# Grouped attention on eight cores: the division by the softmax row sums moved from the probabilities to the outputs

## The diff under test

The exponentials are not divided by their row sums any more before they are turned: TensorE turns them as soon as they are there, and GpSimd's four multiplications per group are gone. VectorE takes the inverses of all four heads at once, at the end of a step, and transposes them in blocks of 32 x 32 (`row_inv` is padded to 32 columns, zeroed once). Four small DMAs store the turned inverses in a row of 512 numbers in DRAM, and one DMA reads that row back into all 128 partitions (`inv_all`). VectorE multiplies the outputs in PSUM by it into SBUF (`o_scaled`, in the place of `yT`), ScalarE copies the high part from there, and VectorE subtracts it to get the low part, which in a middle step now comes after the low parts of the next group's keys and queries. `WO_DVE_LAST` is 2 like `WO_DVE`, so the split of the output weights' low parts is as before.

```diff
--- before.py
+++ after.py
@@ -136,6 +136,12 @@
...
 
+        def wo_dve(p):
+            return WO_DVE_LAST if p == LAST else WO_DVE
+
+        def wo_pool_before(p):
+            return (QPG - WO_DVE) * p
+
         def wq_pieces(g):
...
@@ -188,6 +194,8 @@
...
         oT_lo = sb("oT_lo", [P, QPG, SEQ], F32R)
+        inv_all = sb("inv_all", [P, QPG * SEQ])
+        o_scaled = yT[:, :, :].rearrange("p c s -> p (c s)")
         term_a = sb("term_a", [P, QPG + 1, DIM])
...
@@ -208,7 +216,8 @@
...
         row_sum = sb("row_sum", [P, 2, QPG])
-        row_inv = sb("row_inv", [P, 2, QPG])
+        row_inv = sb("row_inv", [P, 2, SQUARE])
+        inv_turned = sb("inv_turned", [P, 2, SQUARE])
         ints_sb = sb("ints_sb", [P, CC + 2], I32)
...
@@ -223,6 +232,8 @@
...
         other_w = sb("other_w", [P, 2, DIM])
+
+        inv_rows = nc.dram_tensor("inv_rows", [GROUPS, QPG * SEQ], F32, kind="Internal").ap()
 
...
@@ -304,7 +315,10 @@
...
         inv_done = sem("inv_done")
-        normed = sem("normed")
+        inverted = sem("inverted")
+        inv_stored = sem("inv_stored")
+        inv_loaded = sem("inv_loaded")
+        scaled = sem("scaled")
         p_turned = sem("p_turned")
...
@@ -337,6 +351,22 @@
...
 
+            def store_inverses(n):
+
+                sp.wait_ge(inv_done, n + 1)
+                row = inv_rows[n].rearrange("(h q) -> h q", h=QPG)
+                for b in range(P // SQUARE):
+                    sp.dma_start(row[:, b * SQUARE:(b + 1) * SQUARE], inv_turned[b * SQUARE:b * SQUARE + QPG, n % 2, :]
+                                 ).then_inc(inv_stored, 16)
+
+            def spread_inverses(n):
+
+                sp.wait_ge(inv_stored, 16 * (P // SQUARE) * (n + 1))
+                if n >= 1:
+
+                    sp.wait_ge(scaled, n)
+                sp.dma_start(inv_all[:, :], inv_rows[n].partition_broadcast(P)).then_inc(inv_loaded, 16)
+
             sp.dma_start(ints_sb[:, :], ints).then_inc(ints_loaded, 16)
...
@@ -350,8 +380,12 @@
...
 
-            for g in range(3, GROUPS + 3):
-                if g - 3 >= 2:
+            for g in range(3, GROUPS + 4):
+                n = g - 4
+                if n >= 0:
+                    store_inverses(n)
+                    spread_inverses(n)
+                if 2 <= g - 3 < GROUPS:
                     load_wo(g - 3)
...
@@ -414,11 +448,6 @@
...
 
-            def normalise(n, h):
-                pool.wait_ge(inv_done, QPG * n + h + 1)
-                row = probs[:, n % 2, h, :]
-                pool.tensor_scalar(row, row, row_inv[:, n % 2, h:h + 1], 1.0, ALU.mult, ALU.mult).then_inc(normed, 1)
-
             def rope_sum_k(m):
...
...
@@ -666,9 +683,9 @@
...
 
-                    act.wait_ge(pv_done, KC * (p + 1) + (KC * half if p == LAST else 0))
+                    act.wait_ge(scaled, p + 1 + (half if p == LAST else 0))
                     act.activation(oT_hi[:, half * HPO:(half + 1) * HPO, :].rearrange("p h s -> p (h s)"),
-                                   pv_bank(p, half)[0], ACT.Copy).then_inc(oT_hi_done, 1)
+                                   o_scaled[:, half * HPO * SEQ:(half + 1) * HPO * SEQ], ACT.Copy).then_inc(oT_hi_done, 1)
 
...
@@ -788,6 +805,7 @@
...
             dve.memset(ones_row[:, :], 1.0).then_inc(ones_made, 1)
+            dve.memset(row_inv[:, :, :], 0.0).then_inc(inverted, 1)
 
...
@@ -866,23 +884,29 @@
...
 
-            def invert(n, h):
-                dve.wait_ge(exp_done, QPG * n + h + 1)
+            def invert(n):
+                dve.wait_ge(exp_done, QPG * (n + 1))
                 s = n % 2
-                dve.reciprocal(row_inv[:, s, h:h + 1], row_sum[:, s, h:h + 1]).then_inc(inv_done, 1)
+                dve.reciprocal(row_inv[:, s, 0:QPG], row_sum[:, s, :]).then_inc(inverted, 1)
+                dve.wait_ge(inverted, n + 2)
+                dve.transpose(inv_turned[:, s, :], row_inv[:, s, :]).then_inc(inv_done, 1)
 
...
 
-            def outputs_low(p):
-                halves = range(O_PIECES) if p == LAST else (None,)
-                for half in halves:
-                    dve.wait_ge(oT_hi_done, O_PIECES * p + (O_PIECES if half is None else half + 1))
-                    bank_pv, columns = pv_bank(p, half)
-                    low, high = (oT[:, :, :].rearrange("p h s -> p (h s)")[:, columns] for oT in (oT_lo, oT_hi))
-                    dve.tensor_tensor(low, bank_pv, high.bitcast(F32), ALU.subtract).then_inc(oT_lo_done, 1)
+            def scale_outputs(p, half=None):
+                bank_pv, columns = pv_bank(p, half)
+                dve.wait_ge(inv_loaded, 16 * (p + 1))
+                dve.wait_ge(pv_done, KC * (p + 1) + (KC * half if p == LAST else 0))
+                dve.tensor_tensor(o_scaled[:, columns], bank_pv, inv_all[:, columns], ALU.mult).then_inc(scaled, 1)
+
+            def outputs_low(p, half=None):
+                dve.wait_ge(oT_hi_done, O_PIECES * p + (O_PIECES if half is None else half + 1))
+                _, columns = pv_bank(p, half)
+                low, high = (oT[:, :, :].rearrange("p h s -> p (h s)")[:, columns] for oT in (oT_lo, oT_hi))
+                dve.tensor_tensor(low, o_scaled[:, columns], high.bitcast(F32), ALU.subtract).then_inc(oT_lo_done, 1)
 
...
...
@@ -995,24 +1016,25 @@
...
                 shift(LAST, 2)
-                invert(LAST, 0)
                 probs_low(p, 2)
-                invert(LAST, 1)
                 shift(LAST, 3)
-                invert(LAST, 2)
                 probs_low(p, 3)
-                invert(LAST, 3)
                 probs_low(p, 4)
+                invert(LAST)
                 for h in range(WO_DVE):
                     wo_low(p, h)
+                scale_outputs(p)
                 outputs_low(p)
...
                     probs_low(LAST, c)
-                for h in range(WO_DVE):
+                for h in range(WO_DVE_LAST):
                     wo_low(LAST, h)
-                outputs_low(LAST)
+                scale_outputs(LAST, 0)
+                scale_outputs(LAST, 1)
+                for half in range(O_PIECES):
+                    outputs_low(LAST, half)
 
...
...
@@ -1077,13 +1093,15 @@
...
                 if prev:
-                    outputs_low(p)
+                    scale_outputs(p)
                 if nxt and m > 0:
...
                         queries_low(m, i)
-                if cur:
-                    invert(n, 3)
+                if prev:
+                    outputs_low(p)
+                if cur:
+                    invert(n)
                 if m > 0 and w:
...
@@ -1206,7 +1224,7 @@
...
                 if c == 0:
-                    pe.wait_ge(normed, QPG * (p + 1))
+                    pe.wait_ge(exp_done, QPG * (p + 1))
                 if p > 0 and c == (2 if p == LAST else 0):
...
@@ -1230,7 +1248,7 @@
...
 
-                        pe.wait_ge(oT_lo_done, p)
+                        pe.wait_ge(scaled, p)
                 if c == CC:
...
...
@@ -1397,6 +1415,8 @@
...
 
+SQUARE = 32
+
 WQ_DVE_FIRST = (2 * HC, HC - 1, HC - 1)
...
...
```

More of the change, by code:

```diff
@@ L477, in first_scores @@
                 inverse_rms_k(1)
-                normalise(0, 0)
                 rope_sum_k(1)
-                normalise(0, 1)
                 rope_sum_q(1, 0)
@@ L484, in first_scores @@
                 inverse_rms_q(1)
-                normalise(0, 2)
-                normalise(0, 3)
                 gather_kv(1, range(3, CC))
@@ L496, in last_scores @@
                     wo_low(LAST - 1, h)
-                for h in range(QPG):
-                    normalise(LAST, h)
             def last_values():
-                for h in range(WO_DVE, QPG):
+                for h in range(WO_DVE_LAST, QPG):
                     wo_low(LAST, h)
@@ L516, in step @@
                     gather_kt(n, 0)
-                if cur:
-                    normalise(n, 0)
                 if nxt:
@@ L524, in step @@
                         gather_kt(n, 1 + h - WO_DVE)
-                if cur:
-                    normalise(n, 1)
                 if nxt and m > 0:
@@ L538, in step @@
                     cached_v_low(n)
-                    normalise(n, 2)
-                    normalise(n, 3)
                 if m == 0:
@@ L958, in first_scores @@
                     wq_low(1, c)
-                invert(0, 0)
                 shift(0, 1)
@@ L962, in first_scores @@
                 rope_k(1)
-                invert(0, 1)
                 shift(0, 2)
@@ L967, in first_scores @@
                 rope_q(1, 1)
-                invert(0, 2)
                 keys_low(1)
@@ L971, in first_scores @@
                 wkv_low(2, 0)
-                invert(0, 3)
                 wkv_low(2, 1)
+                invert(0)
             def first_rotations():
@@ L1044, in step @@
                     wo_low(p, 0)
-                if cur:
-                    invert(n, 0)
                 if nxt and m > 0:
@@ L1058, in step @@
                 if cur:
-                    invert(n, 1)
-                if cur:
                     shift(n, 2)
```

(8 more changed lines are left out.)

## The program it belongs to

```python
x = x + einsum('bij,bkj->bik', x, adapter[ids])          # x: 8 x 128 x 512
q = rope(rmsnorm(x @ Wq.T)); k = rope(rmsnorm(x @ Wk.T)) # 32 query heads, 8 key heads, 128 wide
v = x @ Wv.T
k_all = concat([k_cache[pages], k]); v_all = concat([v_cache[pages], v])  # 512 cached + 128 new
probs = softmax(where(valid, q @ k_all.T * SCALE, -1e30))
x = x + (probs @ v_all) @ Wo.T
```

## Where the time went without the edit

| | us |
|---|---|
| time, median of 3 runs | 177.36 (176.86 to 177.64) |
| span of the profiled execution | 176.1 (the cores: 174.3 to 176.1) |
| PE busy | 161.6 (92%) |
| DVE busy | 149.4 (85%) |
| ACT busy | 123.4 (70%) |
| POOL busy | 139.6 (79%) |

### Profiler output for the unedited kernel

One profiled execution on the slowest core, in us unless ns is written; L12 is line 12 of the kernel. 1 busy time (PEld: TensorE's weight loads), 2 busy tenths in 40 slices (PEclk: granted clock), 3 DMA queues, 4 the chain that ended last, 5 costly groups with the idle time before them and its releaser, 6 DMA issues.

```text
span 176.1 us, 3050 instructions; the slowest of 8 cores (174.3 to 176.1 us)
## 1 busy us (share of the span) xinstructions
PE 161.6 (92%) x999; PEld 137.9 (78%) x999; DVE 149.4 (85%) x319; ACT 123.4 (70%) x328; POOL 139.6 (79%) x151
## 2 busy tenths in 40 slices
PE   6999399698699799999999999999999999999992
PEld 2468388586577698888998899889987998997891
DVE  3736198997999989999999999999999996788741
ACT  2227179578868486879797879787978785786550
POOL 6860058869999899999999999999999999994050
PEclk9999969999999999999999999999999999999999
DMA  2799958999969226538999455505002400150001
GB/s 59 212 233 289 318 150 233 295 314 338 371 187 330 81 30 269 182 118 229 250 319 309 121 208 164 197 13 225 4 0 32 208 6 0 15 223 0 4 0 60
DMA packets 12517, 29.03 MB, mean 165 GB/s; under 512 B 852, under 2 KB 5206, under 8 KB 11478
## 3 DMA queue, kind: packets, MB, share of 16 engines
q1 hardware_dynamic: 10704, 22.55, 40.4%
q0 software_dynamic: 1792, 6.29, 12.1%
q10 hardware_dynamic: 6, 0.00, 0.0%
HBM read 27.53 MB, written 1.31 MB: 164 GB/s over the span
## 4 chain that ended last, share of the span: by engine, by line
PE 43%; DVE 34%; DMA 11%; issue 5%; POOL 3%; ACT 2%; DVEq 0%; POOLq 0%
DMA w_raw<-qkv_w_t 7%; DVE probs L864 5%; DVE pT_lo L876 5%; DVE w_lo L846 4%; DVE w_lo L840 4%; DVE wo_lo L851 4%; DMA probs<-adapter_w_t,adapter_at 3%; PE ps_late L1179 3%; PE ps_scores L1163 3%; PE ps_early L1217 3%; PE ps_late L1181 3%; PE ps_late L1180 3%; DVE kT_lo L942 3%; PE ps_early L1244 3%; PE ps_out L1284 3%
## 5 line engine op out<-in xcount | busy, mean ns | idle before, releaser
L420 POOL TENSOR_SCALAR probs<-probs,row_inv 128x640 f32<-128x640 f32 x32 | 36.5, 1143 | 2.2 <-DVE row_inv L872 2.0
L593 ACT ACTIVATE probs<-probs,lowest 128x640 f32<-128x640 f32 x32 | 26.6, 833 | 10.3 <-DVE lowest L864 10.3
L1179 PE MATMUL ps_late<-w_lo,yT_hi 128*128 128x256 f32 x88 | 26.0, 296 | 2.7 <-DVE w_lo L840 2.2
L864 DVE CUSTOM_DVE_ANT_0 probs<-ps_scores,mask,rstd 128x640 f32<-128x640 f32 x28 | 24.5, 875 | 3.8 <-PE ps_scores L1163 2.8
L414 POOL TENSOR_TENSOR wo_lo<-wo_raw,wo_hi 128x512 fp32r<-128x512 f32 x16 | 20.7, 1302 | 8.7 <-ACT wo_hi L588 8.7
L1180 PE MATMUL ps_late<-w_hi,yT_hi 128*128 128x256 f32 x88 | 24.9, 283 | 0.0
L1181 PE MATMUL ps_late<-w_hi,yT_lo 128*128 128x256 f32 x88 | 24.8, 282 | 0.0
L570 ACT ACTIVATE w_hi<-w_raw 128x512 fp32r<-128x512 f32 (+1 forms) x36 | 18.7, 584 | 4.1 <-DMA w_raw<-qkv_w_t 4.1
L840 DVE TENSOR_TENSOR w_lo<-w_raw,w_hi 128x512 fp32r<-128x512 f32 (+1 forms) x24 | 17.8, 787 | 3.7 <-ACT w_hi L570 3.7
L588 ACT ACTIVATE wo_hi<-wo_raw 128x512 fp32r<-128x512 f32 x32 | 19.0, 632 | 2.8 <-PE ps_out L1288 2.8
L851 DVE TENSOR_TENSOR wo_lo<-wo_raw,wo_hi 128x512 fp32r<-128x512 f32 x16 | 19.7, 1242 | 1.2 <-ACT wo_hi L588 1.2
(11 more groups left out here) (177 smaller groups left out, 475.8 us busy)
## 6 DMA issues: line engine op xcount, KB each, us to landing
wo_raw<-out_w_t SPq DMA_DIRECT2D x8, 1024.0 KB, 6.0
w_raw<-qkv_w_t SPq DMA_DIRECT2D x7, 1024.0 KB, 11.1
w_raw<-qkv_w_t SPq DMA_DIRECT2D x8, 512.0 KB, 9.2
w_raw<-qkv_w_t POOLq DMA_DIRECT2D x2, 512.0 KB, 8.5
kt_turned<-kt_raw SPq DMA_DIRECT2D x1, 1024.0 KB, 4.6
probs<-x_t SPq DMA_DIRECT2D x1, 256.0 KB, 4.0
out<-out_sb SPq DMA_DIRECT2D x2, 128.0 KB, 1.8
kv_raw<-kv_cache,kv_at POOLq DMA_INDIRECT x8, 8.9
```

The costliest lines, as they stand in the source:

```text
L420: pool.tensor_scalar(row, row, row_inv[:, n % 2, h:h + 1], 1.0, ALU.mult, ALU.mult).then_inc(normed, 1)
L593: act.activation(row, row, ACT.Exp, bias=lowest[:, n % 2, h:h + 1], scale=-1.0, accum_out=row_sum[:, n % 2, h:h + 1]).then_inc(exp_done, 1)
L864: dve.tensor_tensor_reduce(probs[:, s, h, :].rearrange("p (j k) -> p j k", j=2), score_banks(n, h)[:, :, 0:KHALF], mask[:, :].rearrange("p ...
L1179: pe.matmul(psum, yT_hi[:, c, :], w_lo[:, c, columns], start=(c == 0), stop=False)
```

## On the chip

The edit cost 8.0% of the run time.

The kernel after the change takes 191.51 us (median of 4 runs, 190.72 to 191.93) against 177.5 us before: a ratio of 1.080 (95% interval 1.076 to 1.083), 14.0 us slower. The profiled execution spans 190.1 us, its cores 185.4 to 190.1.

A forecast was written before the change was run, and what follows sets the result against it. TensorE and VectorE were taken to hand the limit to each other (PE 92%, DVE 85% busy). Net +1.3 us in seven steps, 9 at most, less 2, plus 1, taken as +5 after absorption: 182.0 us, range 175.5 to 187.5.

The forecast's parts named there:

- The late projection: End of each step: projection starts 2 us late, low part ends 4.1 us after the scores pass, next scores 2.6 us late.
- The credit for a relieved GpSimd: VectorE's subtractions from SBUF, long beside GpSimd's work, and three reciprocals exchanged for a transpose: 1.3 us a step given back.
- Some of the delay is absorbed: Whole kernel: part of the summed delay would not show in the time, so the forecast loss was taken as +5 us.
- The first step and the tail: First step, where GpSimd's multiplications hold up its rotation sums, gives back some 2 us; the tail costs about 1 for scaling.

## Afterwards

### Why the prediction missed: the direction was right, the size was not

The prediction was 182.0 us, 175.5 to 187.5, slower with a chance of 0.7; measured were 191.51 us. The main cause of the loss is that the outputs must now pass through VectorE, behind its last pass over the scores, before ScalarE and TensorE can go on, and that the low part comes later still. With the multiplications gone and no scaling the kernel took 176.6 us, with the scaling and the late low part 188.0, and with the five small DMAs per group as well 191.5. The same scaling and order added to the unchanged kernel, which keeps GpSimd's multiplications, gave 194.0 us against 177.4.

A step can be cut at the end of VectorE's last pass over the scores. From there to the next step's first scores lies the hand-over through ScalarE, VectorE and TensorE; the rest is the main part of the step. On core 6, means of the five middle steps:

| kernel | main part, us | hand-over, us |
|---|---|---|
| before | 15.57 | 2.08 |
| after | 14.64 | 5.18 |
| after, low part straight behind the scaling (core 0) | 14.65 | 4.03 |
| no division, GpSimd waits for VectorE | 14.65 | 2.31 |

- **The late projection: the path was right, its price too low.** It was forecast that the projection starts 2 us late, that the outputs' low part ends 4.1 us behind the last pass over the scores, and that the next scores start 2.6 us late in each step. The first two were right: the projection starts 2.06 us after the pass began, where it had started with it in a late step, and the low part ends 4.07 us behind the pass. The third failed: the next scores start 3.2 us late in a late step (5.16 us behind the pass against 1.97), 3.1 in the mean of five. It does not follow from the 4.1 us either: before, TensorE began with the low part 1.06 us behind the pass, so a low part that ends at 4.1 already makes it 3.0 us late. The runs divide the delay: with the low part put straight behind the scaling the middle steps take 18.7 us in place of 19.8, so its late place costs 1.1 us a step, and on the two fastest cores it was 8 us in all (177.2 and 177.6 us against 185.4 and 185.5); the kernel without division whose GpSimd waits for VectorE takes 16.9, so the scaling in the chain costs 1.8. It is the wait more than the work: the same multiplication on VectorE, without ScalarE or the projection's start waiting for it, cost 4.4 us in all, of 11.4, and most of that by pushing two of VectorE's pairs of subtractions further into GpSimd's.
- **The credit for a relieved GpSimd.** The prediction took 1.3 us a step off, since VectorE's subtractions would get faster without the multiplications. This term was too large. The main part of the step became shorter by 0.9 us in the mean of five (1.5, 0.2 and three times 0.8 to 1.1), and not all of that is the relief: with the multiplications kept and only the scaling and the late low part added, the main part of the last three of these steps was already 0.8 to 0.9 us shorter than before (14.9 us against 15.7 in the third). Nor does the relief come without the delay: the multiplications had kept GpSimd busy while VectorE made its pair of low parts (1.27 us for two). With them gone alone, GpSimd's subtractions fell on that pair (3.28 us), and three steps were 1.2 us longer than before. One wait of GpSimd for VectorE gave 170.3 and 169.7 us in place of 176.6, with a late middle step of 16.9 us against 17.69, 0.8 us less. In the changed kernel this collision is covered by the late projection: with the same wait it took 190.9 us, its steps 19.8 as ever. The sum for a late middle step is then 17.69 - 0.8 + 1.8 + 1.1 = 19.8 us.
- **"Some of the delay is absorbed".** The sum of the prediction stood at 9 us for seven steps, less 2 in the first and plus 1 at the end, 8 in all; it was then cut to 5 with no row behind the cut. This step failed: on a core whose periods no late inverse touched, five steps lost 10.9 us, the start gained 1.9 and the end lost 0.8, 9.8 in sum. What comes back of the delay is already in the shorter main part: net of it a middle step lost 2.2 us, where 1.3 was forecast. Without that cut the forecast would have been 185.5 us, inside its own range but still 6 us low.
- **The inverses' way through DRAM.** The prediction gave it no term at all. With the small DMAs taken out the kernel was 3.5 us faster. In most groups the inverses are in time (2.2 us from store to load, the load issued 13.5 us before use), but in the first and the third group the stores were issued behind the weights in the same queue. On core 4 it took 8.7 us to the load in the first group, behind 1.5 MB, and 8.1 more until it landed at 58.8, and VectorE could only then scale. That their place in the queue is what held them is argued from these times; no run changed it. Five of the eight cores had a late inverse in the first group and four in the third, among them the slowest, and the slowest core sets the time: in the profiled execution it ended at 190.1 us, the fastest two at 185.4 and 185.5.
- **The first step and the tail** were forecast as a gain of 2 us and a loss of 1. The tail lost 0.8. The start gained 1.9 us on core 6, but 0.5 in the median of the eight cores; without the small DMAs it gained 2.4. So the gain was there, and the inverses' DMAs took most of it.

That the direction came out right is owed to the hand-over, which was seen; the size missed by 9.5 us because four terms erred the same way: 3 us of absorption, 3.5 of DMAs, and the delay and the credit in each middle step.

### What to carry to other kernels

Here work moved from a busy but off-path engine onto the hand-over between two engines cost its whole latency in every step, 1.8 us for an operation of 0.69: count from the event that the next engine waits for, not from the busy sums, and if no row shows slack behind it, take nothing off for absorption. Before crediting an engine's removed work, ask what that engine does next in its program and whom it then meets: a filler may be what keeps two engines apart, and one wait can put them apart again. Order counts as much: the outputs' low part behind two other subtractions cost 1.1 us a step and could have stood first. A small DMA with a dependent one behind it needs slack of a full bulk transfer where one is ahead of it in its queue; whether a queue of its own would have helped was not tried.

### What the runs showed of the hardware

- Two subtractions of 128x512 float32 from SBUF take VectorE 1.25 us alone and 3.28 us beside two of GpSimd's, which take 2.98 us there and 2.99 or 2.53 us when they start only behind VectorE's pair; beside GpSimd's multiplication of one tensor by a column VectorE keeps its 1.27 us and GpSimd takes 1.68 us, where 0.79 is its shortest. The Trainium skill (SBUF — State Buffer, section "SBUF: two separate sides") says that VectorE with two SBUF inputs and a GpSimd instruction that reads SBUF hold the ports they share for a whole instruction, and that the one that comes second waits. The trace agrees: without the multiplications the pair became longer by 2.0 us, somewhat less than GpSimd's 2.98, and before it was the multiplication that became longer.
- Four stores of 0.5 KB and the wait for them took 2.2 us from first issue to the dependent load's issue where no weights were issued close ahead, and 8.7 us behind 1.5 MB of weights. The Trainium skill (DMA: Bandwidth & Descriptors, "Anatomy of one DMA") gives about 2.0 us as the fixed cost of one DMA, there of the GpSimd path. These stores, issued by SyncE, took less: from the end of the last one's issue (104.35 + 1.28) to the dependent load's issue at 106.52 it is 0.9 us, and for this queue the measurement decides.
- A stall of TensorE was followed by a lower clock. On core 4 it was busy for 2.50 of 5.00 us ahead of 101 us, part of it waiting behind a late inverse (VectorE 0.95 us), and for the next 3.6 us the granted clock was 0.54, so that it ran most of that stretch at the lower of its two levels, 1.2 GHz; matmuls of 512 columns came 0.43 us apart, against 0.23 in other steps. This is part of that core's 21.33 us period. The windows of core 4 after the change (busy us and count per engine, PEclk the granted clock):

```profile
...
core 4: us, PE busy (x) PEld busy (x) DVE busy (x) ACT busy (x) POOL busy (x), PEclk, DMA share, GB/s
96.00:101.00 5.00, 2.50 (x14) 1.80 (x12) 3.33 (x6) 1.54 (x5) 3.98 (x4) 0.99 0.88 277
101.00:104.60 3.60, 3.51 (x9) 2.79 (x10) 2.66 (x7) 3.60 (x10) 0.16 (x1) 0.54 0.92 341
104.60:109.00 4.40, 4.40 (x34) 4.22 (x33) 3.68 (x6) 2.85 (x9) 3.30 (x3) 1.00 0.08 29
...
```
